# A four-layer graph network on one core: where one store, one transpose and one large write stand in their queues

### What is the reference?

```
h = max(layernorm(x), 0);  x = x + L0(h)   # attention with 4 heads: softmax over each node's edges, then Wo, batch norm
h = max(layernorm(x), 0);  x = x + L1(h)   # weighted sum over edges: deg * (h @ lin1 + b1) + sum(ew * (h @ W)[col]) + h @ lin2 + b2
h = max(layernorm(x), 0);  x = x + L2(h)   # messages weighted by a small network of the edge length, scalar and vector parts
h = max(layernorm(x), 0);  x = x + L3(h)   # normalised sum over edges, then layer norm, relu
```

### What does the change do?

```diff
--- before
+++ after
@@ join, the PE order where there is no projection
                         else:
                             turn(0)
                             for g in range(steps):
+                                products(g)
                                 if g + 1 < steps:
                                     turn(g + 1)
-                                products(g)
@@ first node stage, ACT
                     act.wait_ge(s_marks, 1)
+                    act.wait_ge(s_out, 32)
+                    act.wait_ge(s_small, 32)
+                    act.wait_ge(s_ranked, 16)
                     act.dma_start(edge_marks.rearrange(...), marks.rearrange(...)).then_inc(s_marked, 16)
@@ first node stage, DVE
                     centre(1)
                     for g in range(steps):
-                        store(g)
                         if g + 2 < steps:
                             centre(g + 2)
+                        store(g)
```

### What did one profiled run look like?

The page is one execution under the profiler, slowest core; times in us unless marked ns, Lnnn a source line. Parts: engine busy times, 40 slices in busy tenths (PEclk is TensorE's granted clock), DMA queues, the critical chain, the costliest instruction groups (busy, mean ns, idle before and its releaser), DMA issues. The chain is left out here.

```text
span 9769.0 us, 131915 instructions
## 1 busy us (share of the span) xinstructions
PE 5251.1 (54%) x29478; PEld 4598.8 (47%) x29478; DVE 6386.4 (65%) x17574; ACT 1742.2 (18%) x3229; POOL 7216.1 (74%) x6460
## 2 busy tenths in 40 slices
PE   2334343435555555555555488888888544444443
PEld 1333333334544444555555377777777433333333
DVE  4667676676777776666666588888888533333334
ACT  2222222222222222111111111111111200000001
POOL 3777777772888888888888477777777577777775
PEclk5555555556555555555555699999999655555555
DMA  5555554442666677777777422222222222222221
GB/s 138 129 122 125 129 127 115 113 116 67 109 109 109 110 112 112 110 109 109 110 112 112 98 56 56 57 57 56 56 56 56 55 53 53 53 53 53 53 53 52
DMA packets 1095241, 861.72 MB, mean 88 GB/s; under 512 B 408856, under 2 KB 931359, under 8 KB 1094342
## 3 DMA queue, kind: packets, MB, share of 16 engines
q0 software_dynamic: 386880, 427.12, 25.5%
q1 hardware_dynamic: 677244, 314.33, 14.2%
q10 hardware_dynamic: 30652, 115.04, 3.5%
HBM read 706.10 MB, written 149.64 MB: 88 GB/s over the span
## 5 line engine op out<-in xcount | busy, mean ns | idle before, releaser
L1288 POOL DMA_INDIRECT sums<-sumrows,index x1612 | 2523.0, 1565 | 671.7 <-issue 321.2
L672 POOL DMA_INDIRECT rows<-table,index x1612 | 1611.3, 1000 | 626.2 <-issue 485.2
L1625 POOL DMA_INDIRECT rows<-table,index x1612 | 1525.0, 946 | 569.3 <-issue 490.9
L1429 POOL DMA_INDIRECT rows<-table,index x1612 | 1545.1, 959 | 514.9 <-issue 390.0
L1683 PE MATMUL psS<-hot,rows 128*128 128x128 f32 x3224 | 824.7, 437 | 1210.8 <-issue 1145.9
L1683 PEld LDWEIGHTS psS<-hot,rows 128*128 128x128 f32 x3224 | 717.8, 328 | 1317.7 <-issue 1267.5
L1256 PE MATMUL psX<-same,hotW 128*128 128x128 f32 x3224 | 816.1, 433 | 969.0 <-DVE hotW L1159 968.4
L1658 DVE TENSOR_TENSOR ACC<-ACC,psS 128x128 f32 x1612 | 465.9, 289 | 1204.1 <-PE psS L1683 1090.9
L1256 PEld LDWEIGHTS psX<-same,hotW 128*128 128x128 f32 x3224 | 706.0, 322 | 1093.8 <-DVE hotW L1159 1093.4
L1265 PE MATMUL psV<-win,mix 128*128 128x129 f32 x3224 | 799.0, 425 | 346.2 <-ACT mix L1222 341.2
L1520 PEld LDWEIGHTS psS<-hot,mid 128*128 128x128 f32 x6448 | 868.6, 196 | 37.9 <-issue 4.7
(11 more groups left out here) (303 smaller groups left out, 9561.7 us busy)
## 6 DMA issues: line engine op xcount, KB each, us to landing
win<-table SPq DMA_DIRECT2D x1612, 64.5 KB
srow<-src_f SPq DMA_DIRECT2D x403, 256.0 KB, 4.4
rows<-table,index POOLq DMA_INDIRECT x4836, 2.5
HN<-rel_f ACTq DMA_DIRECT2D x102, 512.0 KB, 4.4
relB<-rel_f ACTq DMA_DIRECT2D x102, 512.0 KB, 4.4
er<-limbs SPq DMA_DIRECT2D x1632, 3.0 KB
sums<-sumrows,index POOLq DMA_INDIRECT x1612
ACC<-edge_marks SPq DMA_DIRECT2D x204, 96.0 KB
```

The source lines that it names most:

```text
L672: nc.gpsimd.indirect_dma_start(out=rows[:, r, k, :], out_offset=None, in_=table0[:, :], in_offset=bass.IndirectOffsetOnAxis(ap=index[:, n ...
L1288: nc.gpsimd.indirect_dma_start(out=sums1[u][:, :], in_=sums[:, s, u, :], in_offset=None, compute_op=ALU.add, out_offset=bass.IndirectOffse ...
L1429: nc.gpsimd.indirect_dma_start(out=rows[:, n % R, u, :], out_offset=None, in_=table2[:, :], in_offset=bass.IndirectOffsetOnAxis(ap=index[: ...
L1625: nc.gpsimd.indirect_dma_start(out=rows[:, n % R, u, :], out_offset=None, in_=table3[:, :], in_offset=bass.IndirectOffsetOnAxis(ap=index[: ...
```

### How fast was the old version?

| | us |
|---|---|
| median of 3 runs (9762.04 to 9766.0) | 9762.43 |
| the profiled execution | 9770.85 |
| its span, first to last instruction | 9769.0 |
| POOL busy, share of the span | 7216.1, 74% |
| DVE busy, share of the span | 6386.4, 65% |
| PE busy, share of the span | 5251.1, 54% |

### What did the forecast say?

POOL's 1612 gathers of 1.30 us were taken to bound the first edge stage; 34 (11.4 included) from an earlier first gather plus 23.4 from the third layer, 57.4 off 9770.85, less 8.4 for the median: 9705, range 9685 to 9728.

### Did it help?

The kernel now needs 0.56% less time.

The changed kernel took **9711.83 us** (median of 5 runs, 9706.38 to 9716.76), the kernel before 9762.43 (5 runs in turn with them, 9761.87 to 9768.65). The ratio is 0.9944 with a 95% interval from 0.9932 to 0.9955: 50.6 us less. The profiled execution took 9709.97, its span 9708.2.

What follows compares the result with a forecast made beforehand.

Steps and rivals of the forecast that it cites:

- DVE's order: First node stage: centring two pieces ahead placed before the store saves 11.4 us, bounds 8 and 15.
- The hand-over cost: First node stage: piece 0's store stands behind piece 2's centre, whose load lands at 20.3, so it ends near 24.
- The cycle of 4.9: First node stage: products 3.15, transposes 1.44 and hand-overs 0.3 make 4.9 us a piece, where it was 7.98.
- The barrier: Before the first edge stage: last small transfers through at 91 without `edge_marks`, less 11.4 is 79.6; index load issued at 80.1.
- The index load: Before the first gather: one small packet per large, 8 x 2.1 = 17 us beyond 3.94, so first gather at 101.
- The marks: First edge stage: large write lands by 127 (116 by another estimate), first score 43 to 45 behind first gather, POOL not held.
- Third layer: PE's products placed ahead of the next transposes: first five stores lose their waits, 22.2, plus 1.2 at the end, 23.4 us.
- Index at once: Rival at the first edge stage's start: index load passes first on every engine, gather at 84, total 9688; chance 0.26.
- Behind the whole write: Rival, same place: index load waits for the whole large write, first gather 116 to 127, total 9720 to 9731; chance 0.13.
- Gathers slower: Rival, whole first edge stage: POOL's stride grows from 1.30, costing 1612 times the growth, 9802 at 1.36; chance 0.05.
- A node stage without gain: Rival: another wait takes the place, in the third layer (total 9727) or first node stage (9716); chance 0.10.
- The six engines: Large write of the marks: 102 partitions give 6 engines with 17 packets each, 36 us, landing at 116 rather than 127.

Runs made afterwards that it cites:

- the halves: The change with the large write of the marks cut into two transfers of half the tiles each, packets 24 KB: 9702.90 us, ratio 0.9936.
- index first: The change, but ACT issues the large write in the next block, behind its four `rel_f` loads and the first index load's landing: 9691.89 us, ratio 0.9909.
- marks behind the fetches: "index first" without ACT's wait for the index load to land before the large write: one run, 9728.10 us, ratio 0.9915.
- spread: The change with the large write cut by partitions into transfers of 96 and 6: 9710.31 us, ratio 0.9949.

### Why was the prediction right, point by point?

Forecast 9705, measured 9711.8, within the range. The mechanism was right at each step but the size of one, the wait of the index load; the sum missed by 7, and the first gather came at 108.1 instead of 101, which is these 7.

- **DVE's order, 11.4 forecast: 14.25** by the limbs and all behind them (the difference of `REL<-REL,HN`, 86.65 to 72.40), and 13.9 in the first gather where it is the only change. The bounds (8 to 15) held it. Two errors of opposite sign lie in it. The hand-over cost was set by piece 2's load landing at 20.3; in this execution it landed by 12.1 (the two loads issued at 1.2 and 1.8 took 8.0 and 10.3), and centring it at 14.33 waited for nothing, so the hand-over was cheap. Against that stand the 4.50 for the ring and the 2.92 for piece 3's load, neither in the sum. The cycle of 4.9 was met on average: the five from the store at 26.27 to that at 50.21 took 4.8 each (4.0, 8.2 with the wait for the ring, 4.7, 3.3 and 3.7).
- **The barrier, forecast 80: 75.7.** Of the 4.4 by which the index load was issued earlier than forecast (75.74 for 80.1), 2.9 come from the order of DVE, the rest from my 91 for the last small transfers.
- **The index load: the step that was mis-sized.** The prediction had "one small packet for one large, 8 x 2.1 = 17 us". One for one is right, by the view of queues and by the halves. But not 8 large packets pass, 11 do, since three go ahead of the first small one. And 2.1 us is the mean over the packets of all engines, while a load is as late as its slowest engine: in the change the 11 took 20.8 us on each of the two fastest engines and 28.8 to 31.2 on the other four, 2.8 each on the slowest, whose closing packet came at 106.88, 1.2 ahead of the first gather. Beyond the 3.94 this made 28.4 instead of 17, 11.4 more, and the earlier barrier gave 4.4 back: 7.0, which is the miss. Why three go ahead is not settled.
- **The marks.** Forecast to land at 116 to 127, from a write of up to 47.5: it took 49.7, until 124.70, and the first score came 45.9 behind the first gather instead of 43 to 45. The distance held nearly, POOL was not held up (between 140 and 2210 its one large entry in the view of waits is 477.9 of issue), and "index first" shows how much cover there was to spare: 72.
- **Third layer, 23.4 forecast: 23.2**, six stores without a wait as said.
- **The rivals.** *Index at once* needs another order: in "index first" and "marks behind the fetches" the write comes later, and the gather starts 4.5 and 3.8 behind the issue. In the change as written it was refuted by 32.3. *Behind the whole write* came closest in time (108 against its 116 to 127), and the halves refute it, 14 gained where the write gained 5, as do the packets: 11 of an engine's 17 had passed. The sentence of the Trainium skill behind this rival ("DMA: Bandwidth & Descriptors", "Queues, rings and completion order": an engine serves a whole packet of several descriptors before it changes queue) does not agree with ten for ten in 96 to 100; it could be at work in the three that go ahead, but no run here shows that. *Gathers slower*: 308 in 400 us, no. *A node stage without gain*: both gained.
- **The six engines.** What the Trainium skill ("DMA: Bandwidth & Descriptors", "Why a DMA increments its semaphore by 16 and not by 1") gave for 102 partitions is borne out by "spread": 96 partitions kept 97.0% of 16 engines busy and made 303 GB/s, while the change's write kept 38.4%, that is 6.1 engines; its 102 packets fall on six engines, 17 on each. The 4.8 engines of the earlier trace rows are a mean over a stretch in which two of the six were through, by 118 and 120. The estimate of 36 us for the write didn't hold here, beside other loads: it took 49.7, and the slowest engine needed 47.1 for its 17.

### What carries over to other kernels?

When a long write is moved off a barrier, look at what is issued in the microsecond behind it: a small load on which the next stage waits paid one large packet for each of its own here, and three more ahead, on those engines that carried the write, and it ended with the slowest of them. Issue the small load first and the write behind it; the later landing of the write cost nothing here, as its own waiter had work in front. How short a head start is enough was not tested: in all three kernels with this order the write's first packet came after the load had landed. And judge such a move by the start of the pacing engine's first instruction, not by the barrier: here the barrier moved 56 us and the gather 27.

### What was unexpected of the hardware?

- From the issue of a load of 16 KB to the gather that waits for it there were 4.5 us when a write of 5 MB came behind it, and 32 us when it was issued 0.8 us behind the write, although ten of 16 engines were free and 89 of its 144 packets passed in 2 us. It is as late as its slowest engine, on which three packets of 48 KB went first and then one between each two of its own.
- The same write took 49.7 us on 102 partitions in one transfer and 26 us as 96 + 6.
- SP's own issues were slow beside the write. That SP was held because its packets waited on the engines that carried the write is not shown. In the kernel before, where the write has landed when the first load of `er` is issued, the longest of these issues is 1.9 us. Of the 1632 in the change the median took 0.33 us, the longest 17.8:

```profile
L637 SPq DMA_DIRECT2D er<-limbs x1632: 332/333/17825, 81.8 to 2126.9; - x182
```
